# A transformer layer on one core: projections of the second batch as fp32r products, row maxima written to the stack by DMA without a transpose

### What does this kernel compute?

```python
xn = layernorm(x, ln1_w, ln1_b)
shift_a, scale_a = split(t_emb @ wt_attn + bt_attn, 2)
xn = xn * (1 + scale_a) + shift_a
q, k, v = heads(xn @ wq + bq), heads(xn @ wk + bk), heads(xn @ wv + bv)
attn = softmax(q @ k^T / sqrt(16))
x = x + (attn @ v) @ wo + bo
xn = layernorm(x, ln2_w, ln2_b)
shift_f, scale_f = split(t_emb @ wt_ffn + bt_ffn, 2)
xn = xn * (1 + scale_f) + shift_f
x = x + gelu(xn @ w1 + b1) @ w2 + b2
```

### What was edited?

- The Q, K and V projections of batch 1 become three fp32r products each. GpSimd splits the three weights into parts (kept where the feed-forward weights come later), ScalarE writes the transposed tokens twice, once as fp32 and once rounded, and GpSimd subtracts for the low part. The first batch's projections stay plain fp32.
- The deviations and the normalisation of batch 1 are moved ahead in the head; the order of the pieces in the lead is changed.
- The "turn" is gone from TensorE and VectorE. The two DMAs of a pair read the maxima as they lie, 128 partitions of 8 values each, and write them one after another into the row. The queries in the stack are therefore interleaved: query q of tile t stands at column 8q + t.
- To match, the split of Q writes its parts with a step of 8 columns, the maxima products take their 128 queries at a step of 8 columns, the score products take runs of 4 columns, the transposes of the sums take a step of 4, and the copy of the sums takes all 512 values instead of 272.
- The stack of pair 0 is loaded in six whole loads after the fourth split, instead of in halves.

The diff, cut to its core:

```diff
-        sums_sb = [w[:, :, :].rearrange("p c d -> p (c d)")[:, 0:2 * TB * VW].rearrange("p (t h w) -> p t h w", t=TB, h=2)
+        xn_parts = xn2_of_1
+        w_parts = {side: [w[:, :, i * D:(i + 1) * D] for w in (w1_high, w1_low)] for i, side in enumerate("QKV")}
+
+
+        sums_sb = [w[:, :, :].rearrange("p c d -> p (c d)").rearrange("p (t h w) -> p t h w", t=TB, h=2)
                    for w in (wq_sb, wk_sb)]
...
-        turned_in = {TB * (p + 1) - LEAD: ("turn", p, 0) for p in range(PAIRS)}
-        early = (pieces(("Q", 1, 1), ("T", 2, 0), ("T", 2, 1)) + projections(2, 0) +
-                 pieces(("V", 2, 0), ("V", 2, 1), ("K", 1, 1), ("T", 3, 0), ("T", 3, 1)) + projections(2, 1) +
-                 projections(3, 0) + projections(3, 1) + pieces(("V", 3, 0), ("V", 3, 1)))
+        early = (pieces(("T", 2, 0), ("T", 2, 1), ("Q", 1, 1), ("K", 1, 1), ("T", 3, 0), ("T", 3, 1)) +
+                 projections(2, 0) + projections(3, 0) + pieces(("V", 2, 0), ("V", 2, 1)) +
+                 projections(2, 1) + projections(3, 1) + pieces(("V", 3, 0), ("V", 3, 1)))
+        early_whole = pieces(("Q", 1, 1), ("K", 1, 1))
         spread(-LEAD, 3, early)
         spread(73, 1, pieces(("A", 0, 0), ("A", 0, 1), ("O", 0, 0), ("O", 0, 1),
...
-            return [parts[:, 2 * (side == "K") + n, tgl * 512:(tgl + 1) * 512] for n in range(2)]
+            if side == "K":
+                return [parts[:, 2 + n, tgl * 512:(tgl + 1) * 512] for n in range(2)]
+
+            tiles = slice(4 * tgl, 4 * tgl + 4)
+            return [parts[:, n, :].rearrange("p (q t) -> p t q", t=TB)[:, tiles, :] for n in range(2)]
+
+        def same_shape(item, whole):
+
+            return whole.rearrange("p (t q) -> p t q", q=P) if item[0] == "Q" else whole
...
-                engine.dma_start(stack[row:row + HD, slot:slot + 2, tokens].bitcast(F32),
-                                 parts[p0:p0 + HD, q_part:3 + k_part:2 + k_part - q_part, tokens].bitcast(F32)
+                engine.dma_start(stack[row:row + HD, slot:slot + 2, :].bitcast(F32),
+                                 parts[p0:p0 + HD, q_part:3 + k_part:2 + k_part - q_part, :].bitcast(F32)
...
-            loads = 2 * len(TERMS) * 16
-            return stack_in[p % SLOTS], loads * (p // SLOTS + 1) + (loads if p % SLOTS == 0 else 0)
-
+            return stack_in[p % SLOTS], 2 * len(TERMS) * 16 * (p // SLOTS + 1)
...
             def store_max(p):
-                sp.wait_ge(*finished(("turn", p, 0)))
+
+                sp.wait_ge(neg_ready, p + 1)
                 for h in range(2):
                     row = ROWS * h + KS
                     sp.dma_start(stack[row:row + 1, 2 * (p % SLOTS), :].bitcast(F32),
-                                 neg_max_t[TB * h:TB * h + TB, p % 2, :].bitcast(F32)).then_inc(max_row_in[p % 2], 16)
+                                 neg_max[:, p % 2, TB * h:TB * h + TB].bitcast(F32)).then_inc(max_row_in[p % 2], 16)
...
-            sp.wait_ge(full_split, 2)
-            for h in range(2):
-                load_head(sp, 0, h, HALVES[0])
-
             sp.wait_ge(full_split, 4)
-            load_head(sp, 0, 0, HALVES[1])
+            load_head(sp, 0, 0)
             sp.wait_ge(*loaded(0))
...
-            for tg in (2, 3):
+
+            def normalise(tg):
                 pool.wait_ge(rstd_ready, tg + 1)
 
                 pool.wait_ge(act_psum, place["T", tg - 2, DC - 1])
                 normalise1(nc.gpsimd, tg)
+
+            def second_part(tg):
+                tokens = slice((tg % 2) * 512, (tg % 2) * 512 + 512)
+                for c in range(DC):
+                    pool.wait_ge(*finished(("T", tg, c)))
+                    nc.gpsimd.tensor_tensor(xn_parts[:, 1, c, tokens], xn_t[:, c, tokens],
+                                            xn_parts[:, 0, c, tokens], ALU.subtract).then_inc(xn_split, 1)
+
+            normalise(2)
+            split_weights("Q")
+            split_weights("K")
+            normalise(3)
+            split_weights("V")
+            second_part(2)
+            second_part(3)
...
-                nc.gpsimd.tensor_copy(high, whole_result(item)).then_inc(full_high, 1)
+                whole = same_shape(item, whole_result(item))
+                nc.gpsimd.tensor_copy(high, whole).then_inc(full_high, 1)
                 pool.wait_ge(full_high, n + 1)
-                nc.gpsimd.tensor_tensor(low, whole_result(item), high, ALU.subtract).then_inc(full_split, 1)
+                nc.gpsimd.tensor_tensor(low, whole, high, ALU.subtract).then_inc(full_split, 1)
...
                     tokens = slice(tgl * 512, (tgl + 1) * 512)
-                    pe.wait_ge(*finished(("T", 2 * b + tgl, piece)))
-                    if piece == 0:
-                        pe.wait_ge(wqk_in, 32)
                     feats = slice(c * P, (c + 1) * P)
-                    mm = nc.tensor.matmul(to, (wq_sb if kind == "Q" else wk_sb)[:, piece, feats],
-                                          xn_t[:, piece, tokens], start=(piece == 0), stop=(piece == DC - 1))
+                    if b == 0:
+                        pe.wait_ge(*finished(("T", 2 * b + tgl, piece)))
+                        if piece == 0:
+                            pe.wait_ge(wqk_in, 32)
+                        mm = nc.tensor.matmul(to, (wq_sb if kind == "Q" else wk_sb)[:, piece, feats],
+                                              xn_t[:, piece, tokens], start=(piece == 0), stop=(piece == DC - 1))
+                    else:
+                        pe.wait_ge(xn_split, DC * tgl + piece + 1)
+                        if piece == 0:
+                            pe.wait_ge(qkv_split, 2)
+                        mm = three_products(to, [w[:, piece, feats] for w in w_parts[kind]],
+                                            [xn_parts[:, n, piece, tokens] for n in range(2)],
+                                            piece == 0, piece == DC - 1)
                     if piece == DC - 1:
                         mm.then_inc(act_psum, 1)
                 elif kind == "V":
                     _, tg, pr = item
                     token = ((4 * tg + 2 * pr + piece) % TB) * P
-                    if piece == 0:
-                        pe.wait_ge(*finished(("T", tg, DC - 1)))
-                        pe.wait_ge(wv_in, 16)
-                    for k in range(DC):
-                        last = nc.tensor.matmul(to[:, piece * D:(piece + 1) * D], xn_t[:, k, token:token + P],
-                                                wv_sb[:, k, :], start=(k == 0), stop=(k == DC - 1))
+                    if tg < TG // B:
+                        if piece == 0:
+                            pe.wait_ge(*finished(("T", tg, DC - 1)))
+                            pe.wait_ge(wv_in, 16)
+                        for k in range(DC):
+                            last = nc.tensor.matmul(to[:, piece * D:(piece + 1) * D], xn_t[:, k, token:token + P],
+                                                    wv_sb[:, k, :], start=(k == 0), stop=(k == DC - 1))
+                    else:
+                        if piece == 0:
+                            pe.wait_ge(xn_split, DC * (tg % 2) + DC)
+                            pe.wait_ge(qkv_split, 3)
+                        for k in range(DC):
+                            last = three_products(to[:, piece * D:(piece + 1) * D],
+                                                  [xn_parts[:, n, k, token:token + P] for n in range(2)],
+                                                  [w[:, k, :] for w in w_parts["V"]], k == 0, k == DC - 1)
                     if piece == 1:
                         last.then_inc(act_psum, 1)
-                elif kind == "turn":
-                    _, p, _ = item
-                    pe.wait_ge(neg_ready, p + 1)
-                    nc.tensor.transpose(to[0:2 * TB, 0:P], neg_max[:, p % 2, :].bitcast(F32),
-                                        ident[:, :]).then_inc(dve_psum, 1)
                 elif kind == "out":
                     _, p, _ = item
                     pe.wait_ge(out_t_ready, p + 1)
                     for t in range(4):
-                        last = nc.tensor.transpose(to[:, t * P:(t + 1) * P], out_t[:, t * P:(t + 1) * P], ident[:, :])
+                        last = nc.tensor.transpose(to[:, t * P:(t + 1) * P],
+                                                   out_t[:, :].rearrange("r (q t) -> r t q", t=4)[:, t, :], ident[:, :])
...
                 nc.tensor.matmul(psum[:, bank["M", unit, side, h], :],
-                                 stack_side(p, h, KS, 0)[:, qc * P:(qc + 1) * P],
+                                 stack_side(p, h, KS, 0).rearrange("r (q t) -> r t q", t=TB)[:, qc, :],
                                  stack_side(p, h, KS, 1)[:, side * 512:(side + 1) * 512],
                                  start=True, stop=True).then_inc(smax_psum, 1)
 
@@ -760,7 +795,7 @@
                 half, h = divmod(j, 2)
                 for free in bank_free(("E", step, j)):
                     pe.wait_ge(*free)
```

(119 more changed lines are left out.)

### What does the profiler show before the change?

The page is one execution under the profiler, slowest core; times in us unless marked ns, Lnnn a source line. Parts: engine busy times, 40 slices in busy tenths (PEclk is TensorE's granted clock), DMA queues, the critical chain, the costliest instruction groups (busy, mean ns, idle before and its releaser), DMA issues.

```text
span 508.7 us, 9199 instructions
## 1 busy us (share of the span) xinstructions
PE 500.3 (98%) x3520; PEld 258.6 (51%) x3520; DVE 400.9 (79%) x741; ACT 339.2 (67%) x631; POOL 157.7 (31%) x148
## 2 busy tenths in 40 slices
PE   7999999999999999999999999999999999999997
PEld 4565453334333343334334444343334289898987
DVE  7367789999999999999999899999980067566271
ACT  1443348888888888888886768989898851413040
POOL 3033810112022571020824908921120701930000
PEclk9999999999999999999999999999999999999999
DMA  8269100325135053152253505050000000101011
GB/s 269 61 95 134 43 1 2 38 28 63 21 45 63 3 64 48 18 62 26 41 89 141 62 2 63 2 64 1 2 2 1 1 1 1 43 1 41 1 42 43
DMA packets 12559, 21.97 MB, mean 43 GB/s; under 512 B 2274, under 2 KB 8964, under 8 KB 12036
## 3 DMA queue, kind: packets, MB, share of 16 engines
q1 hardware_dynamic: 11564, 20.14, 23.8%
q10 hardware_dynamic: 952, 1.25, 0.9%
HBM read 6.57 MB, written 2.10 MB: 17 GB/s over the span
## 4 chain that ended last, share of the span: by engine, by line
PE 94%; DMA 2%; DVE 1%; SPq 1%; ACT 1%; issue 1%; ACTq 0%
PE psum L780 25%; PE psum L752 23%; PE psum L744 18%; PE psum L764 10%; PE psum L666 6%; PE psum L711 3%; PE psum L677 3%; PE psum L690 2%; DVE neg_half L1032 1%; DMA full<-in_L_cond_bv 1%; PE psum L617 1%; PE psum L655 1%; PE psum L700 1%; PE psum L719 1%; DMA stack<-neg_max_t 1%; PE psum L684 1%
## 5 line engine op out<-in xcount | busy, mean ns | idle before, releaser
L1032 DVE TENSOR_REDUCE neg_half<-psum 128x1 f32<-128x512 f32 x512 | 316.0, 679 | 19.2 <-PE psum L752 17.3
L876 ACT ACTIVATE probs<-psum 128x512 f32<-128x512 f32 x512 | 272.7, 600 | 47.4 <-PE psum L764 46.8
L764 PE MATMUL psum<-stack 49*128 49x512 f32 x512 | 182.5, 450 | 0.1
L752 PE MATMUL psum<-stack 48*128 48x512 f32 x512 | 176.8, 443 | 0.7 <-DMA stack<-neg_max_t 0.7
L780 PE MATMUL psum<-probs,v_sb 128*17 128x256 f32 (+1 forms) x1496 | 146.6, 464 | 0.2 <-ACT probs L876 0.2
L752 PEld LDWEIGHTS psum<-stack 48*128 48x128 f32 x512 | 77.9, 185 | 116.3 <-DVE neg_half L1032 58.0
L764 PEld LDWEIGHTS psum<-stack 49*128 49x128 f32 x512 | 80.1, 184 | 15.2 <-ACT probs L876 12.4
L546 POOL TENSOR_TENSOR rsum<-wq_sb,minus_one 128x16 f32<-128x16 f32 x8 | 23.3, 2910 | 115.7 <-ACT wq_sb L864 115.7
L884 ACT ACTIVATE hid_full<-psum,cols 128x512 f32<-128x512 f32 x32 | 21.7, 689 | 51.5 <-PE psum L744 51.5
L780 PEld LDWEIGHTS psum<-probs,v_sb 128*17 128x17 f32 x1496 | 24.8, 95 | 57.4 <-issue 29.1
L744 PE MATMUL psum<-w_high,stack 128*128 128x256 f32 x256 | 47.0, 283 | 0.0
(11 more groups left out here) (89 smaller groups left out, 400.4 us busy)
## 6 DMA issues: line engine op xcount, KB each, us to landing
stack<-parts SPq DMA_DIRECT2D x90, 128.0 KB, 4.4
w_sb<-in_L_cond_w SPq DMA_DIRECT2D x2, 1024.0 KB, 8.9
out_dram<-x_sb SPq DMA_DIRECT2D x8, 256.0 KB, 2.2
x_sb<-in_x SPq DMA_DIRECT2D x3, 512.0 KB, 6.9
stack<-parts SPq DMA_DIRECT2D x9, 64.0 KB, 2.5
x_sb<-in_x ACTq DMA_DIRECT2D x1, 512.0 KB, 3.4
attn<-in_L_cond_wt_attn ACTq DMA_DIRECT2D x1, 512.0 KB, 6.2
attn<-in_L_cond_wt_ffn SPq DMA_DIRECT2D x1, 512.0 KB, 8.1
```

Source lines behind the costliest of these rows:

```text
L752: nc.tensor.matmul(psum[:, bank["M", unit, side, h], :], stack_side(p, h, KS, 0)[:, qc * P:(qc + 1) * P], stack_side(p, h, KS, 1)[:, side ...
L764: nc.tensor.matmul(psum[:, bank["E", step, j], :], stack_side(p, h, KS + 1, 1)[:, kc * P:(kc + 1) * P], queries[:, half, :, :], start=True ...
L876: nc.scalar.activation(probs[:, step % PROBS, j, :], psum[:, bank["E", step, j], :], ACT.Exp, scale=SCALE).then_inc(act_done, 1)
L1032: nc.vector.tensor_reduce(neg_half[:, p % 2, side, TB * h + qc:TB * h + qc + 1], psum[:, bank["M", unit, side, h], :], axis=AX_X, op=ALU.m ...
```

### How long did it take before?

| what | before |
|---|---|
| time, median of 3 runs | 509.13 us |
| the profiled execution's own time | 510.7 us |
| its span | 508.7 us |
| TensorE busy (PE) | 500.3 us, 98% |
| VectorE busy (DVE) | 400.9 us, 79% |
| ScalarE busy (ACT) | 339.2 us, 67% |
| GpSimd busy (POOL) | 157.7 us, 31% |
| DVE busy between 120 and 300 us | 174.18 of 180 us |
| ACT busy between 120 and 300 us | 151.62 of 180 us |
| first maxima product, last maximum | 35.75 us, 380 us |

### What did the forecast say?

It took TensorE to bound the lead, and VectorE's maxima, with TensorE's weight loads waiting for VectorE, the main loop. Projections 3.4 plus turns 4.3 minus additions 1 gave 6.7 us less, about 502.5 us, range 498.5 to 509.

### Did it help?

Change in run time: +3.7%.

The changed kernel takes 528.11 us, the median of 4 runs (527.17 to 529.18), against 509.32 us for the kernel before in the same runs: a ratio of 1.0373, with a 95% interval of 1.0345 to 1.0401. It is 19 us slower where 6.7 us less was forecast.

What follows compares the result with a forecast made beforehand.

Steps and rivals of the forecast that it cites:

- the weight load of the maxima: Main loop, TensorE: load of 185 ns before the maxima products; the sum held no term for a longer one.
- the interleaving as the strongest way to the other side: Maxima's loads doubled by reading every eighth column: 0.4 us shows in each of 128 steps, about 560 us; slower at all: 0.15.
- The path: TensorE never rests in the lead; VectorE does nearly only maxima in the main loop, idling 5.4 us before them in 180 us.
- Projections: Lead, batch 1: three fp32r products replace plain ones, 16 of 512 and 16 of 256 columns, 3.4 us less.
- nearly all of it should show: Lead: a three-piece projection step falls from about 3.2 to 2.8 us, just above VectorE's four maxima of 2.7 us.
- GpSimd, said to idle there: Lead: the splitting for the projections falls to GpSimd, which was taken to idle there.
- Turns: Each pair's turn, 268 ns on VectorE and 277 ns on TensorE, goes: about 0.27 us for 16 pairs, 4.3 us less.
- additions: Larger copy of the sums and later stack for pair 0, taken together as 1 us more.
- the stack of pair 0: Lead: it comes later and may delay the first maxima by up to 1 us.
- The copy of the sums: ScalarE, each pair: the larger copy adds some 0.2 us, mostly hidden.
- The row's DMA of small pieces: Each pair: 256 small pieces, but four steps between last maximum and first score needing it are enough.

### Why was the prediction wrong?

The main cause: the maxima products load as their weights 128 queries that now lie 32 bytes apart in the stack. The load takes 313 ns instead of 185 ns, 512 times, and TensorE hands its tiles to VectorE later: VectorE idled 34.4 us before its maxima, and 15.9 us in the same kernel with plain loads. Putting this one slice back to neighbouring columns took the changed kernel from 528.1 to 502.4 us; putting the strided slice alone into the kernel before took that from 508.7 to 532.3 us.

- The step that failed is a term that the sum put at nothing: it took the weight load of the maxima at its old 185 ns. The prediction did name the interleaving as the strongest way to the other side (loads doubled, 0.74 us a step of which 0.4 us shows, about 560 us), but left it outside its range, and it had read no load of columns that lie apart. As a size that rival was about twice too large: the load grew by 128 ns, 0.51 us for four, and 25.7 us over 128 steps is 0.20 us a step. In the lead, where the chain is almost all TensorE, a group of four maxima products grew from 0.66 to 0.81 us. The loads overlap one another there: the four of the first group lie within 0.30 us of the records before and 0.56 us after, where four of 313 ns end to end would take 1.25 us. Neighbours in such a group belong to the two heads, which lie on different rows; that this is why they overlap is not shown. The weight loads of such a group, before and then after (start us, us):

```profile
35.75 0.30 PEld L752 LDWEIGHTS psum<-stack 48*128 48x128 f32 x4 [0.76 <-issue]
...
33.52 0.56 PEld L787 LDWEIGHTS psum<-stack 48*128 48x128 f32 x4 [0.76 <-issue]
```

- The path was also told too simply. The prediction said VectorE bounds the main loop, and VectorE was indeed busy for 174.2 of 180 us between 120 and 300 us. But TensorE's products stood in the records for 179.3 of the same 180 us, and 94% of the chain that ended last ran over TensorE. So 0.15 to 0.2 us more a step on TensorE was not absorbed, and VectorE's busy time fell to 166.6 us in that stretch.

- Projections, forecast 3.4 us less. The rates were right: on the chain of the lead, batch 1's projections fell from about 22.1 to about 18.6 us with plain loads, some 3.5 us (the sums of their pieces; before, the four pieces of batch 0 are taken off, and after, the one piece that ran beneath ScalarE's writes is added at 0.77 us). But the claim that nearly all of it should show failed: with the projections alone the kernel before became 1.5 us faster (508.65 to 507.14 us). ScalarE now writes each transposed tile of batch 1 twice (0.78 and 0.67 us), and TensorE's next projection needs the PSUM bank that the last tile holds until then. Of the 2.8 us that the chain spends there about 1.4 us are lost, as TensorE has 0.77 and 0.66 us of other work meanwhile. The lead as a whole became 2.4 us shorter, and about 1 us of that does not come out in the whole time; why is open. GpSimd, said to idle there, was busy for 20.1 of the 36 us from 36 to 72 us, yet no wait for it stands on the chain.

- Turns, forecast 4.3 us less, and additions, forecast 1 us more. Between the kernel with the projections alone and the changed kernel with plain loads lie 4.8 us, 4.1 us when only runs at the full granted clock are compared (506.3 and 502.3 us). That is a net figure, which also holds the additions and the rest of the interleaving. It fits 0.27 us for each of 16 pairs with next to nothing for the additions; the two were not measured apart. A small part lies in the lead and was not thought of: with faster projections the first turn made TensorE wait 0.25 us for VectorE's maxima.

- What the traces show of the additions: the stack of pair 0 was no delay, as the first maxima product came at 33.6 us, and at 33.7 us in a kernel with the old head and the full clock. The copy of the sums grew from 392 to 593 ns on ScalarE, which had room. The row's DMA of small pieces landed in a median of 2.0 us, and no wait for it stands on the chain of the changed kernel's lead or of its page.

- So the sum of the forecast, 6.7 us less, is near to what the change brings with plain loads: 6.3 us (508.65 to 502.38 us), or 5.7 us at the full granted clock. That is partly luck, as it is made of 1.5 and 4.8 us where 3.4 and, with the additions taken off, 3.3 us were forecast. With the strided loads the change costs 19 us.

The Trainium skill, page "SBUF — State Buffer", section "Door 1: The DMA port swizzle (why `[64,N]` ≈ `[32,N]`)", says that SBUF has lines of 16 bytes and that at least two accesses to a line are needed for full bandwidth. By that rule the trace agrees: weights two to a line (a step of 8 bytes) loaded in 192 ns, one to a line in 308 to 315 ns, and moving operands of four to a line kept their 450 ns (451 ns). The same passage puts the stride that is free at 4 values of fp32; here the step of 4 values was slow (308 ns), and the measurement decides. That the line is the mechanism is inferred from where the jump lies; steps of 3 columns or runs that straddle lines were not tried, and the size of the penalty is not always the same (see the transposes below).

### What carries over to other kernels?

When a layout is changed to save a transpose, list every operand that is read through it, the weight side too, and measure the load of one at the new step before pricing the rest: here a step of 2 fp32 columns cost 7 ns a load and one of 4 cost 123 ns. If an interleaving is needed, keep the weights at neighbouring columns; the moving operand took runs of 4 neighbouring columns at no measured cost. No correct kernel with such a layout was run here: the 502.4 us are the time of one whose maxima belong to other queries.

Where two engines are both above 95% busy, neither has slack to hide the other's extra time. Taking some 0.27 us a pair off both showed nearly in full, and of the 0.51 us a step that the longer loads added on TensorE alone, partly beneath its products, 0.20 us showed.

When an engine's reading of a PSUM tile gets longer, look at what takes that bank next: two writes in place of one cost about 1.4 us through a bank that the plan handed on too early.

### What did the runs show of the hardware?

- A strided weight load reaches its neighbours: the score products' plain loads went from 184 to 190 ns, while their products did not get longer (450 ns before, 445 ns after).
- The transposes of the sums, read at a step of 16 bytes, had their loads go from 140 to 209 ns (64 of them). That is 69 ns more for 128 columns, where the same step cost the maxima's loads 123 ns; why the two differ is open.
- GpSimd slows when it writes at a step of 32 bytes: the rounding copy of the split, over Q and K together (only Q is written at that step), went from 612 to 882 ns, off the path.
- In the head of the kernel before TensorE rested for 1.14 us ahead of 11.31 us, and the granted clock was 0.74 of full speed from 11 to 12 us, 0.50 (the lower level, 1.2 GHz) from 12 to 14 us, and 1.00 again after 15 us, at a cost of some 2 us. The kernel with strided score products rested for 0.44 us there and fell to 0.50 too; the one with weights at a step of two columns rested for 0.53 and 0.34 us and stayed at 1.00. What decides between them is open.
